# Feed-forward on one Trainium2 core: both lanes side by side in the first product, one PSUM bank per chunk

## The chip, the cores and the metric

The kernel runs on one core of one Trainium2 chip. The metric is device time in microseconds for one execution, taken as the median of several runs. A core has five engines with instruction streams of their own: TensorE (PE in the rows, with its weight loads as PEld), VectorE (DVE), ScalarE (ACT), GpSimd (POOL) and SyncE (SP, which only issues DMAs here). They meet through semaphores alone. Matrix products land in PSUM, which has 8 banks of 512 float32 columns by 128 partitions.

## The reference

Sixteen rows of a batch, each 256 tokens by 256 features, go through four layers. The change touches only the end of the third and what stands around it:

```python
h = _ln(x) * g2 + beta2                    # normalise each token over its 256 features
ff = _gelu2(h @ W1 + b1) @ W2 + b2         # 256 -> 1024 -> 256, gelu2(x) = x * sigmoid(1.702 x)
x = x + ff
# last layer: each group of four features is rotated by two angles of the row (theta, phi)
```

## The kernel before

The program is a chain of stages: conditioning, the first two layers, attention, and `feed_forward`, which runs from about 732 us to the end of the span. Only `feed_forward` (from line 1350) is changed.

Float32 products are made of three products of a high and a low part: `matmul3` (lines 377 to 381) issues high x high, high x low and low x high into the same accumulation, each a matmul with a weight load of its own. A tile with `_part` in its name holds the two parts; ACT writes the high part with a copy (rounded to fp32r), DVE writes the low part by a subtraction.

The 16 rows of the batch are taken in 8 pairs; the two rows of a pair are called lanes (`LANES` = 2). Each engine runs the same three-step shape, `turns`: `prepare` for both lanes of pair 0, then for each pair `work(i, next_)`, in which `next_` prepares the next pair at a place that each engine chooses for itself.

For one lane, *prepare* is: DVE takes statistics of the tokens (line 1472 on); POOL raises the variance to -1/2 (`c_rs`, line 1529); DVE normalises (`normalised`, line 1484); PE turns the result with 4 transposes (line 1414); ACT applies g2 and beta2 (line 1445, two instructions of 256 columns) and copies the high part (line 1450); DVE subtracts the low part (`low`, line 1491). POOL also adds the second bias to x in that time (line 1531), after `norm`.

For one pair, *work* on PE is: first product of lane 0 (48 matmuls of 256 columns: 8 chunks m of 128 hidden units, 2 depths k, 3 parts), first product of lane 1 (48 more), second product of lane 0 (48 matmuls of 256 columns), the 4 transposes of the next pair's lane 0, second product of lane 1 (48), the 4 transposes of the next pair's lane 1. Each lane has four PSUM banks. Two chunks share a bank, so that ACT is told once per bank (`ff_mm`), applies gelu in two instructions of 256 columns (line 1458), then copies the 512 columns to the high part (line 1462), and DVE subtracts (line 1501). PE waits for that (`ff_lo`) per pair of chunks, in the second product. DVE then adds the product to x (`c_x`, line 1512, semaphore `x5`), and POOL rotates the lane in six instructions (lines 1543 to 1552); SP stores it.

The order that matters around the change: on DVE, before the pair's loop body ends, the subtractions of lane 0, `normalised` of the next lane 0, the subtractions of lane 1, `normalised` of the next lane 1, then x5 and `low` of lane 0, x5 and `low` of lane 1. On POOL: power, wait for `norm`, bias of the next lane 0; the same for the next lane 1; then the rotations of the present pair. PE's first product of a lane waits only for that lane's `h_lo`.

Of the kernel before, what the change touches and what calls it, by code (L numbers as in the profile page):

```python
# [13 lines left out]
F32 = mybir.dt.float32  # L14
# [1335 lines left out]
def feed_forward(nc, a, t, ps, out):  # L1350
# [4 lines left out]
    BANKS = FC // 2  # L1355
    PAIRS = B // LANES
    with ExitStack() as ctx:  # L1357
        def per_lane(name, shape, dt=F32):
            return [ctx.enter_context(nc.sbuf_tensor(f"{name}{l}", shape, dt)) for l in range(LANES)]
# [2 lines left out]
            return ctx.enter_context(nc.semaphore(name))  # L1362

        norm = per_lane("c_norm", [P, TC, D])
        h = per_lane("c_h", [P, DC, S])
        h_part = per_lane("c_h_part", [P, 2, DC, S], F32R)
        act_ = per_lane("c_act", [P, FC, S])
        a_part = per_lane("c_act_part", [P, 2, FC, S], F32R)
# [14 lines left out]
        def bank(l, j):  # L1383
            return ps[:, BANKS * l + j, :]
# [23 lines left out]
        @block.tensor  # L1408
        def _(pe):
            def prepare(i, l):  # L1410
                pe.wait_ge(s["norm"], LANES * i + (l + 1))
                for c in range(DC):
                    for r in range(TC):
                        last = pe.transpose(bank(l, 1)[:, c * S + r * P:c * S + (r + 1) * P], norm[l][:, r, c * P:(c + 1) * P],  # L1414
                                            t["ident"][:, :])
                last.then_inc(s["normT"], 1)

            def work(i, next_):
                n = [LANES * i + (l + 1) for l in range(LANES)]
                for l in range(LANES):  # L1420
                    pe.wait_ge(s["h_lo"], n[l])
                    for m in range(FC):
                        for k in range(DC):
                            last = matmul3(pe, bank(l, m // 2)[:, (m % 2) * S:(m % 2 + 1) * S], parts(w1, k, m * P, (m + 1) * P),
                                           parts(h_part[l], k, 0, S), k == 0, k == DC - 1)
                        if m % 2:
                            last.then_inc(ff_mm, 1)
                for l in range(LANES):
                    for c in range(TC):
                        for k in range(FC):  # L1430
                            if c == 0 and k % 2 == 0:
                                pe.wait_ge(ff_lo, BANKS * LANES * i + (BANKS * l + k // 2 + 1))
                            last = matmul3(pe, bank(l, 0)[:, c * D:(c + 1) * D], parts(a_part[l], k, c * P, (c + 1) * P),
                                           parts(w2, k, 0, D), k == 0, k == FC - 1)
                    last.then_inc(s["out_mm"], 1)
                    next_(l)
            turns(pe, prepare, work)

        @block.scalar
        def _(act):  # L1440
            def prepare(i, l):
                n = LANES * i + (l + 1)
                act.wait_ge(s["normT"], n)
                for c in range(DC):
                    last = act.activation(h[l][:, c, :], bank(l, 1)[:, c * S:(c + 1) * S], ACT.Identity,  # L1445
                                          bias=vecs[:, VEC["beta2"] + c:VEC["beta2"] + c + 1],
                                          scale=vecs[:, VEC["g2"] + c:VEC["g2"] + c + 1])
                last.then_inc(s["h"], 1)
                act.wait_ge(s["h"], n)
                act.activation(h_part[l][:, 0, :, :], h[l][:, :, :], ACT.Copy).then_inc(s["h_hi"], 1)  # L1450

            def work(i, next_):
                for l in range(LANES):
                    for j in range(BANKS):
                        n = BANKS * LANES * i + (BANKS * l + j + 1)
                        act.wait_ge(ff_mm, n)
                        for m in (2 * j, 2 * j + 1):
                            last = act.activation(act_[l][:, m, :], bank(l, j)[:, (m % 2) * S:(m % 2 + 1) * S],  # L1458
                                                  ACT.Gelu_apprx_sigmoid, bias=vecs[:, VEC["ff_b1"] + m:VEC["ff_b1"] + m + 1])
                        last.then_inc(ff_act, 1)  # L1460
                        act.wait_ge(ff_act, n)
                        act.activation(a_part[l][:, 0, 2 * j:2 * j + 2, :], act_[l][:, 2 * j:2 * j + 2, :],  # L1462
                                       ACT.Copy).then_inc(ff_hi, 1)
                for l in range(LANES):
                    next_(l)
            turns(act, prepare, work)

        @block.vector
        def _(dve):
            def statistics(i, l):  # L1470
                for r in range(TC):
                    last = dve.bn_stats(bn[l][:, r, :], t["x3"][:, bass.ds(LANES * i + l, 1), r, :].rearrange("p o d -> p (o d)"))  # L1472
                last.then_inc(s["own"], 1)
                wait_apart(dve, s["own"], 2 * LANES * i + (2 * l + 1))
                for r in range(TC):
# [12 lines left out]
            def low(i, l):  # L1488
                n = LANES * i + (l + 1)
                dve.wait_ge(s["h_hi"], n)  # L1490
                dve.tensor_tensor(h_part[l][:, 1, :, :], h[l][:, :, :], h_part[l][:, 0, :, :].bitcast(F32),  # L1491
                                  ALU.subtract).then_inc(s["h_lo"], 1)

            def work(i, more):
                if more:
                    for l in range(LANES):
                        statistics(i + 1, l)
                for l in range(LANES):
                    for j in range(BANKS):
                        dve.wait_ge(ff_hi, BANKS * LANES * i + (BANKS * l + j + 1))  # L1500
                        dve.tensor_tensor(a_part[l][:, 1, 2 * j:2 * j + 2, :], act_[l][:, 2 * j:2 * j + 2, :],  # L1501
                                          a_part[l][:, 0, 2 * j:2 * j + 2, :].bitcast(F32), ALU.subtract).then_inc(ff_lo, 1)
                    if more:
                        normalised(i + 1, l)
                for l in range(LANES):
                    n = LANES * i + (l + 1)
                    dve.wait_ge(s["out_mm"], n)
                    dve.wait_ge(s["x4b"], n)
                    if not more:

                        dve.wait_ge(s["rotated"], LANES * (i - 1) + (l + 1))
                    dve.tensor_tensor(x5[l][:, :, :], bank(l, 0).rearrange("p (c d) -> p c d", c=TC), x4(i, l),  # L1512
                                      ALU.add).then_inc(s["x5"], 1)
                    if more:
                        low(i + 1, l)

            for step in (statistics, normalised, low):
                for l in range(LANES):
                    step(0, l)
            with dve.Fori(0, PAIRS - 1) as i:  # L1520
                work(i, True)
            work(PAIRS - 1, False)

        @block.gpsimd
        def _(pool):
# [89 lines left out]
```

## Time and profile before

| what | us |
|---|---|
| median of 3 runs (lowest, highest) | 944.07 (943.11, 945.72) |
| the profiled execution: its time, its span | 943.05, 941.3 |
| PE busy in the span | 793.2 (84%) |
| DVE, ACT, POOL busy | 642.8, 600.6, 593.4 |
| first product's matmuls, 768 of 256 columns (lines 379 to 381, `c_h_part`), busy | 74.2 + 73.4 + 73.4 |
| second product's matmuls, as many (`c_act_part`), busy | 73.0 + 72.5 + 72.4 |

The span is the time from the first to the last instruction of the profiled execution; 1.75 us of its time lie outside. Busy times of PE count overlapping matmuls with their modelled ends, so the distance from the start of one matmul to the start of the next is the better price of one, and the rows further down are read that way. A timeline row shows its start, its length, the engine, the line, the operation, the tiles written and read, the shape and how many instructions it merges; what stands in square brackets is the engine's idle time before it and who ended it.

### The profile page before, as it was taken

The numbers are of one execution on the slowest core, as the hardware profiler recorded it, in microseconds if no ns is written. First come the engines' busy times: TensorE is split into PE (matmuls) and PEld (weight loads), VectorE is DVE, ScalarE is ACT, GpSimd is POOL, SyncE is SP. The second block draws the span as 40 slices with busy tenths as digits, with TensorE's granted clock in tenths as the row PEclk, the third lists the DMA queues.
The fourth block names the chain that finished last, engine by engine and source line by source line (L and its number), as shares of the span: only waits on it lengthen the run. The fifth ranks groups of instructions, "written<-read, shape, count | busy, mean of one in ns | idle before, by whom it ended". The sixth has DMA issues, their size and how long they took to land. (4 is left out here: it accounts for less than half of the span.)

```text
span 941.3 us, 20923 instructions
## 1 busy us (share of the span) xinstructions
PE 793.2 (84%) x5813; PEld 667.0 (71%) x5814; DVE 642.8 (68%) x2184; ACT 600.6 (64%) x1282; POOL 593.4 (63%) x464
## 2 busy tenths in 40 slices
PE   3669878879737787998989889988988799999996
PEld 2658667667535566777667677766765699999996
DVE  4367998998726476888768778777876545555542
ACT  2036555556316586898868788887877556666662
POOL 1134665666576586878877787887872256666653
PEclk9589989899968899999989999999999799999999
DMA  8610111000049988999998999999980000000000
GB/s 280 192 34 21 39 46 42 25 24 24 13 156 268 270 229 254 273 275 273 286 263 249 260 278 267 273 272 278 267 251 2 1 23 22 23 22 22 22 17 28
DMA packets 125761, 137.99 MB, mean 147 GB/s; under 512 B 12748, under 2 KB 115060, under 8 KB 125588
## 3 DMA queue, kind: packets, MB, share of 16 engines
q1 hardware_dynamic: 123668, 133.26, 48.7%
q10 hardware_dynamic: 1728, 3.15, 1.0%
q0 software_dynamic: 320, 1.05, 0.3%
q8 instruction: 21, 0.34, 0.2%
q14 instruction: 24, 0.20, 0.1%
HBM read 112.48 MB, written 21.00 MB: 142 GB/s over the span
## 5 line engine op out<-in xcount | busy, mean ns | idle before, releaser
L1332 POOL TENSOR_TENSOR b_bias<-b_bias,b_mask_sum 128x1024 f32<-128x1024 f32 x128 | 302.0, 2381 | 92.5 <-DMA b_bias<-in_fside_Bx16xSxS 89.5
L1182 ACT ACTIVATE b_prob<-b_prob,b_lowest 128x256 f32<-128x256 f32 x512 | 223.1, 504 | 8.6 <-DVE b_lowest L1268 8.6
L1268 DVE CUSTOM_DVE_ANT_0 b_prob<-ps,b_bias 128x256 f32<-128x256 f32 x512 | 190.6, 420 | 11.9 <-PE ps L1087 6.1
L1100 PE MATMUL ps<-ident,b_prob 128*128 128x128 f32 x1024 | 162.6, 282 | 15.1 <-ACT b_prob L1182 9.5
L1100 PEld LDWEIGHTS ps<-ident,b_prob 128*128 128x128 f32 x1024 | 128.7, 145 | 46.7 <-issue 14.6
L1087 PE MATMUL ps<-b_k_stack,b_q_stack 96*128 96x512 f32 x256 | 122.7, 482 | 39.9 <-DMA b_q_stack<-q_rows 33.3
L1189 ACT ACTIVATE b_pT<-ps 128x512 f32<-128x512 f32 x160 | 95.4, 596 | 67.3 <-PE ps L1100 64.7
L1276 DVE COPY b_pT<-ps 128x512 f32<-128x512 f32 x96 | 66.0, 687 | 36.3 <-PE ps L1100 36.0
L1087 PEld LDWEIGHTS ps<-b_k_stack,b_q_stack 96*128 96x128 f32 x256 | 50.5, 198 | 45.4 <-issue 33.9
L379 PE MATMUL ps<-c_h_part,w_ff 128*128 128x256 f32 x256 | 74.2, 290 | 0.8 <-DVE c_h_part L1491 0.8
L381 PE MATMUL ps<-c_h_part,w_ff 128*128 128x256 f32 x256 | 73.4, 287 | 0.0
L380 PE MATMUL ps<-c_h_part,w_ff 128*128 128x256 f32 x256 | 73.4, 287 | 0.0
L379 PE MATMUL ps<-w_ff,c_act_part 128*128 128x256 f32 x256 | 73.0, 285 | 0.0
L381 PE MATMUL ps<-w_ff,c_act_part 128*128 128x256 f32 x256 | 72.5, 283 | 0.0
L380 PE MATMUL ps<-w_ff,c_act_part 128*128 128x256 f32 x256 | 72.4, 283 | 0.0
L1114 PE MATMUL ps<-b_pT,b_v 128*32 128x256 f32 x1024 | 70.0, 392 | 0.6 <-DVE b_ctx L1288 0.6
L1501 DVE TENSOR_TENSOR c_act_part<-c_act,c_act_part 128x512 fp32r<-128x512 f32 x64 | 47.3, 740 | 30.7 <-ACT c_act_part L1462 29.8
L578 ACT ACTIVATE a_f<-a_v,shift,scale 128x256 f32<-128x256 f32 x64 | 35.1, 595 | 38.5 <-DVE a_v L701 38.4
L1445 ACT ACTIVATE c_h<-ps,vecs 128x256 f32<-128x256 f32 x32 | 16.4, 561 | 67.2 <-PE ps L1414 67.2
L1531 POOL TENSOR_TENSOR x<-x,rows 128x512 f32 (+1 forms) x16 | 23.6, 1477 | 52.5 <-DVE c_norm L1484 52.5
L1458 ACT ACTIVATE c_act<-ps,vecs 128x256 f32<-128x256 f32 x128 | 53.0, 465 | 1.6 <-PE ps L381 1.5
L759 POOL TENSOR_TENSOR a_st<-a_st,halves 128x1 f32<-128x1 f32 x32 | 24.6, 768 | 44.6 <-DVE a_st L692 44.6
(201 smaller groups left out, 2066.7 us busy)
## 6 DMA issues: line engine op xcount, KB each, us to landing
b_bias<-in_fside_Bx16xSxS SPq DMA_DIRECT2D x64, 1024.0 KB, 7.8
b_k_stack<-k_rows SPq DMA_DIRECT2D x192, 64.0 KB, 3.1
b_q_stack<-q_rows SPq DMA_DIRECT2D x96, 128.0 KB, 5.9
k_rows<-b_k SPq DMA_DIRECT2D x16, 512.0 KB, 6.0
q_rows<-b_q SPq DMA_DIRECT2D x16, 512.0 KB, 3.5
x_lane<-in_x SPq DMA_DIRECT2D x16, 256.0 KB, 2.7
out<-c_rot SPq DMA_DIRECT2D x16, 256.0 KB, 2.1
b_x_rows<-x SPq DMA_DIRECT2D x15, 256.0 KB, 6.7
```

The costliest lines, as they stand in the source:

```text
L379: pe.matmul(out, lhs[0], rhs[0], start=first, stop=False)
L380: pe.matmul(out, lhs[0], rhs[1], start=False, stop=False)
L381: return pe.matmul(out, lhs[1], rhs[0], start=False, stop=last)
L1087: pe.matmul(ps[:, S_BANK + x % 4, :], q_stack[:, pair, c * P:(c + 1) * P], k_stack[:, pair, :, :].rearrange("p j s -> p (j s)"), start=Tru ...
L1100: last = pe.transpose(ps[:, T_BANK + x % 2, j * P:(j + 1) * P], prob[:, x % NP_, j * P:(j + 1) * P], t["ident"][:, :])
L1114: last = pe.matmul(ps[VW * h:VW * (h + 1), V_BANK, 0:S], v_ones[l][:, kc, g * GH + h, :], pT[:, x // GU % 2, h, kc, :], start=(kc == 0), s ...
L1182: act.activation(prob[:, r, j * S:(j + 1) * S], prob[:, r, j * S:(j + 1) * S], ACT.Exp, bias=lowest[:, r, j:j + 1], scale=-1.0).then_inc(e ...
L1189: act.activation(pT[:, x // GU % 2, 2 * p:2 * p + 2, :, c * P:(c + 1) * P], ps[:, T_BANK + x % 2, :].rearrange("p (j c q) -> p j c q", j=2 ...
L1268: dve.tensor_tensor_reduce(prob[:, r, j * S:(j + 1) * S], ps[:, S_BANK + x % 4, j * S:(j + 1) * S], bias[:, g, 2 * p + j, c, :], -1.0, 3.0 ...
L1276: dve.tensor_copy(pT[:, x // GU % 2, 2 * p:2 * p + 2, :, c * P:(c + 1) * P], ps[:, T_BANK + x % 2, :].rearrange("p (j c q) -> p j c q", j= ...
L1332: pool.tensor_tensor(bias[:, g, :, c, :], bias[:, g, :, c, :], mask_sum[l][:, c:c + 1, :].to_broadcast([P, GH, S]), ALU.add).then_inc(bias ...
L1458: last = act.activation(act_[l][:, m, :], bank(l, j)[:, (m % 2) * S:(m % 2 + 1) * S], ACT.Gelu_apprx_sigmoid, bias=vecs[:, VEC["ff_b1"] + ...
```

## The change

The first product is made for both lanes at once. `c_h`, `c_h_part`, `c_act` and `c_act_part` become one tile for both lanes, with the lanes side by side in the 512 columns. A chunk m is then 6 matmuls of 512 columns into bank m, all 8 banks in turn; there are 48 such matmuls for a pair. ACT applies gelu to one chunk in one instruction of 512 columns, copies it, and DVE subtracts it; all three are told chunk by chunk. The second product keeps its 96 matmuls of 256 columns and writes to banks 0 and 1; the first product of the next pair waits there for `x5` of either lane. Both lanes of the next pair are turned (into banks 2 and 3) after the second product of lane 0. DVE runs `normalised` for both lanes after all 8 subtractions, and both `low` after x5 of lane 0.

```diff
-                for l in range(LANES):
-                    pe.wait_ge(s["h_lo"], n[l])
-                    for m in range(FC):
-                        for k in range(DC):
-                            last = matmul3(pe, bank(l, m // 2)[:, (m % 2) * S:(m % 2 + 1) * S], parts(w1, k, m * P, (m + 1) * P),
-                                           parts(h_part[l], k, 0, S), k == 0, k == DC - 1)
-                        if m % 2:
-                            last.then_inc(ff_mm, 1)
+                pe.wait_ge(s["h_lo"], LANES * i + LANES)
+                for m in range(FC):
+                    if m < LANES:
+                        pe.wait_ge(s["x5"], LANES * i + (m + 1))
+                    for k in range(DC):
+                        last = matmul3(pe, ps[:, m, :], parts(w1, k, m * P, (m + 1) * P), parts(h_part, k, 0, LANES * S),
+                                       k == 0, k == DC - 1)
+                    last.then_inc(ff_mm, 1)
                 for l in range(LANES):
                     for c in range(TC):
+                        at = l * S + c * P
                         for k in range(FC):
-                            if c == 0 and k % 2 == 0:
-                                pe.wait_ge(ff_lo, BANKS * LANES * i + (BANKS * l + k // 2 + 1))
-                            last = matmul3(pe, bank(l, 0)[:, c * D:(c + 1) * D], parts(a_part[l], k, c * P, (c + 1) * P),
+                            if l == 0 and c == 0:
+                                pe.wait_ge(ff_lo, FC * i + (k + 1))
+                            last = matmul3(pe, ps[:, OUT_BANK + l, c * D:(c + 1) * D], parts(a_part, k, at, at + P),
                                            parts(w2, k, 0, D), k == 0, k == FC - 1)
                     last.then_inc(s["out_mm"], 1)
-                    next_(l)
+                    if l == 0:
+                        for lane in range(LANES):
+                            next_(lane)
...
-                for l in range(LANES):
-                    for j in range(BANKS):
-                        n = BANKS * LANES * i + (BANKS * l + j + 1)
-                        act.wait_ge(ff_mm, n)
-                        for m in (2 * j, 2 * j + 1):
-                            last = act.activation(act_[l][:, m, :], bank(l, j)[:, (m % 2) * S:(m % 2 + 1) * S],
-                                                  ACT.Gelu_apprx_sigmoid, bias=vecs[:, VEC["ff_b1"] + m:VEC["ff_b1"] + m + 1])
-                        last.then_inc(ff_act, 1)
...
+                for m in range(FC):
+                    n = FC * i + (m + 1)
+                    act.wait_ge(ff_mm, n)
+                    act.activation(act_[:, m, :], ps[:, m, :], ACT.Gelu_apprx_sigmoid,
+                                   bias=vecs[:, VEC["ff_b1"] + m:VEC["ff_b1"] + m + 1]).then_inc(ff_act, 1)
+                    act.wait_ge(ff_act, n)
+                    act.activation(a_part[:, 0, m, :], act_[:, m, :], ACT.Copy).then_inc(ff_hi, 1)
...
-                for l in range(LANES):
-                    for j in range(BANKS):
-                        dve.wait_ge(ff_hi, BANKS * LANES * i + (BANKS * l + j + 1))
...
-                    if more:
+                for m in range(FC):
+                    dve.wait_ge(ff_hi, FC * i + (m + 1))
+                    dve.tensor_tensor(a_part[:, 1, m, :], act_[:, m, :], a_part[:, 0, m, :].bitcast(F32),
+                                      ALU.subtract).then_inc(ff_lo, 1)
+                if more:
+                    for l in range(LANES):
                         normalised(i + 1, l)
...
-                    if more:
-                        low(i + 1, l)
-
+                    if more and l == 0:
+                        for lane in range(LANES):
+                            low(i + 1, lane)
+
+            dve.sem_inc(s["x5"], LANES)
...
-                    pool.wait_ge(s["x5"], n)
+                    pool.wait_ge(s["x5"], n + LANES)
```

## Rows read from the trace of the kernel before

**Rows 1.** Busy time by stretch: length, PE, PEld, DVE, ACT, POOL, PEclk, DMA share, GB/s

```profile
735.40:745.70 10.30, 7.08 (x30) 6.28 (x31) 6.46 (x18) 6.06 (x10) 3.89 (x4) 0.50 0.00 0
...
814.70:838.60 23.90, 23.90 (x203) 23.90 (x202) 12.54 (x27) 15.60 (x31) 14.20 (x16) 1.00 0.06 22
```

**Rows 2.** Timeline of PE where second product, transposes and next first product meet

```profile
812.06 0.28 PE L381 MATMUL ps<-w_ff,c_act_part 128*128 128x256 f32 x1
...
814.22 0.28 PE L381 MATMUL ps<-w_ff,c_act_part 128*128 128x256 f32 x1
814.35 0.60 PE L1414 MATMUL ps<-ident,c_norm 128*128 128x128 f32 x4
814.70 0.36 PE L379 MATMUL ps<-c_h_part,w_ff 128*128 128x256 f32 x1
```

**Rows 3.** Timeline of PE in attention: fp32r products, a score of 512 columns, transposes

```profile
323.95 0.28 PE L381 MATMUL ps<-b_x,w_Wk 128*128 128x256 f32 x1
324.06 0.40 PE L1087 MATMUL ps<-b_k_stack,b_q_stack 96*128 96x512 f32 x1
324.30 0.27 PE L1100 MATMUL ps<-ident,b_prob 128*128 128x128 f32 x1
...
502.46 0.28 PE L381 MATMUL ps<-w_Wo,b_c 128*128 128x256 f32 x1
502.58 0.41 PE L1087 MATMUL ps<-b_k_stack,b_q_stack 96*128 96x512 f32 x1
502.82 0.38 PE L1100 MATMUL ps<-ident,b_prob 128*128 128x128 f32 x2
```

**Rows 4.** Timeline of PE: first product at clock 0.50; plain float32 products of the first layers

```profile
742.30 0.41 PE L379 MATMUL ps<-c_h_part,w_ff 128*128 128x256 f32 x1
...
743.37 0.41 PE L381 MATMUL ps<-c_h_part,w_ff 128*128 128x256 f32 x1
...
72.61 3.62 PE L515 MATMUL ps<-a_f,w_sr_w 128*128 128x256 f32 x16
76.07 1.89 PE L515 MATMUL ps<-a_f,w_W_in 128*128 128x256 f32 x8
```

**Rows 5.** Timeline of all engines where the feed-forward begins

```profile
735.40 0.73 DVE L1484 TENSOR_SCALAR c_norm<-x,c_mv,c_rs 128x256 f32<-128x256 f32 x2
...
738.17 0.73 DVE L1484 TENSOR_SCALAR c_norm<-x,c_mv,c_rs 128x256 f32<-128x256 f32 x2 [2.04 <-POOL c_rs L1529]
...
740.85 0.29 PEld L379 LDWEIGHTS ps<-c_h_part,w_ff 128*128 128x128 f32 x1 [1.18 <-DVE c_h_part L1491]
...
741.82 1.28 ACT L1458 ACT_TABLE_LOAD   x1
741.83 0.69 DVE L1491 TENSOR_TENSOR c_h_part<-c_h,c_h_part 128x512 fp32r<-128x512 f32 x1 [1.03 <-ACT c_h_part L1450]
```

**Rows 6.** Timelines of ACT and DVE: gelu, copy, subtraction, next lane's normalising

```profile
799.67 0.82 ACT L1458 ACTIVATE c_act<-ps,vecs 128x256 f32<-128x256 f32 x2
800.52 0.63 ACT L1462 ACTIVATE c_act_part<-c_act 128x512 fp32r<-128x512 f32 x1
801.06 0.82 ACT L1458 ACTIVATE c_act<-ps,vecs 128x256 f32<-128x256 f32 x2
...
799.79 0.69 DVE L1501 TENSOR_TENSOR c_act_part<-c_act,c_act_part 128x512 fp32r<-128x512 f32 x1 [0.70 <-ACT c_act_part L1462]
800.40 0.73 DVE L1484 TENSOR_SCALAR c_norm<-x,c_mv,c_rs 128x256 f32 x2
```

**Rows 7.** Timeline of POOL: the power for the next lane 1

```profile
802.99 1.15 POOL L1529 TENSOR_TENSOR c_rs<-c_rv,halves 128x2 f32<-128x2 f32 x1
```

**Rows 8.** Timelines of ACT and DVE after the transposes of a next lane

```profile
814.98 1.02 ACT L1445 ACTIVATE c_h<-ps,vecs 128x256 f32<-128x256 f32 x2 [4.51 <-PE ps L1414]
...
814.66 0.69 DVE L1512 TENSOR_TENSOR c_x<-ps,x 128x512 f32<-128x512 f32 x1 [3.22 <-PE ps L381]
816.70 0.83 DVE L1491 TENSOR_TENSOR c_h_part<-c_h,c_h_part 128x512 fp32r<-128x512 f32 x1 [1.35 <-ACT c_h_part L1450]
```

More of the change, by code:

```diff
@@ L1354, in feed_forward @@
     w2 = t["ff"][:, :, DC * FF:].rearrange("p h (k m) -> p h k m", m=D)
-    BANKS = FC // 2
+    OUT_BANK, NORM_BANK = 0, LANES
     PAIRS = B // LANES
@@ L1364, in feed_forward @@
         norm = per_lane("c_norm", [P, TC, D])
[L1365 to L1368, printed above, removed]
+        h = ctx.enter_context(nc.sbuf_tensor("c_h", [P, DC, LANES * S], F32))
+        h_part = ctx.enter_context(nc.sbuf_tensor("c_h_part", [P, 2, DC, LANES * S], F32R))
+        act_ = ctx.enter_context(nc.sbuf_tensor("c_act", [P, FC, LANES * S], F32))
+        a_part = ctx.enter_context(nc.sbuf_tensor("c_act_part", [P, 2, FC, LANES * S], F32R))
         x5 = per_lane("c_x5", [P, TC, D])
@@ L1381, in feed_forward, with tokens @@
         stored = [sem(f"c_stored{l}") for l in range(LANES)]
-        def bank(l, j):
-            return ps[:, BANKS * l + j, :]
+        def tokens(l):
+            return slice(l * S, (l + 1) * S)
         def x4(i, l):
@@ L1413, in prepare @@
                     for r in range(TC):
-                        last = pe.transpose(bank(l, 1)[:, c * S + r * P:c * S + (r + 1) * P], norm[l][:, r, c * P:(c + 1) * P],
-                                            t["ident"][:, :])
+                        last = pe.transpose(ps[:, NORM_BANK + l, c * S + r * P:c * S + (r + 1) * P],
+                                            norm[l][:, r, c * P:(c + 1) * P], t["ident"][:, :])
                 last.then_inc(s["normT"], 1)
             def work(i, next_):
-                n = [LANES * i + (l + 1) for l in range(LANES)]
@@ L1444, in prepare @@
                 for c in range(DC):
-                    last = act.activation(h[l][:, c, :], bank(l, 1)[:, c * S:(c + 1) * S], ACT.Identity,
+                    last = act.activation(h[:, c, tokens(l)], ps[:, NORM_BANK + l, c * S:(c + 1) * S], ACT.Identity,
                                           bias=vecs[:, VEC["beta2"] + c:VEC["beta2"] + c + 1],
@@ L1449, in prepare @@
                 act.wait_ge(s["h"], n)
-                act.activation(h_part[l][:, 0, :, :], h[l][:, :, :], ACT.Copy).then_inc(s["h_hi"], 1)
+                act.activation(h_part[:, 0, :, tokens(l)], h[:, :, tokens(l)], ACT.Copy).then_inc(s["h_hi"], 1)
             def work(i, next_):
-                for l in range(LANES):
-                    for j in range(BANKS):
-                        n = BANKS * LANES * i + (BANKS * l + j + 1)
-                        act.wait_ge(ff_mm, n)
-                        for m in (2 * j, 2 * j + 1):
-                            last = act.activation(act_[l][:, m, :], bank(l, j)[:, (m % 2) * S:(m % 2 + 1) * S],
-                                                  ACT.Gelu_apprx_sigmoid, bias=vecs[:, VEC["ff_b1"] + m:VEC["ff_b1"] + m + 1])
-                        last.then_inc(ff_act, 1)
-                        act.wait_ge(ff_act, n)
-                        act.activation(a_part[l][:, 0, 2 * j:2 * j + 2, :], act_[l][:, 2 * j:2 * j + 2, :],
-                                       ACT.Copy).then_inc(ff_hi, 1)
+                for m in range(FC):
[5 more added lines that the diff above has]
+                    act.activation(a_part[:, 0, m, :], act_[:, m, :], ACT.Copy).then_inc(ff_hi, 1)
                 for l in range(LANES):
@@ L1490, in low @@
                 dve.wait_ge(s["h_hi"], n)
-                dve.tensor_tensor(h_part[l][:, 1, :, :], h[l][:, :, :], h_part[l][:, 0, :, :].bitcast(F32),
+                dve.tensor_tensor(h_part[:, 1, :, tokens(l)], h[:, :, tokens(l)], h_part[:, 0, :, tokens(l)].bitcast(F32),
                                   ALU.subtract).then_inc(s["h_lo"], 1)
@@ L1511, in work @@
                         dve.wait_ge(s["rotated"], LANES * (i - 1) + (l + 1))
-                    dve.tensor_tensor(x5[l][:, :, :], bank(l, 0).rearrange("p (c d) -> p c d", c=TC), x4(i, l),
+                    dve.tensor_tensor(x5[l][:, :, :], ps[:, OUT_BANK + l, :].rearrange("p (c d) -> p c d", c=TC), x4(i, l),
                                       ALU.add).then_inc(s["x5"], 1)
-                    if more:
-                        low(i + 1, l)
+                    if more and l == 0:
+                        for lane in range(LANES):
+                            low(i + 1, lane)
+            dve.sem_inc(s["x5"], LANES)
             for step in (statistics, normalised, low):
```

2 lines of the change are left out of this document (removed).

## The prediction

> **What bounds the kernel now.** I read the busy time by stretch first, and only for the feed-forward, since nothing else is touched. A pair takes 23.90 us, PE is busy in all of it at a granted clock of 1.00, while ACT works 15.60, POOL 14.20 and DVE 12.54 us of it [rows 1]. So PE's own issue sets the period. The timeline of PE shows what it is made of: from 812.06 to 814.22 lie 18 matmuls, 0.120 us from start to start; four transposes hold PE for some 0.43 us, 0.35 until the next product starts and 0.08 by which that first matmul is longer than the others (0.36 against 0.28); nothing stalls between second product, transposes and the next first product [rows 2]. Worked out: 192 x 0.120 + 2 x 0.43 = 23.90 us, which is the period. So a gain can only come from fewer PE microseconds, and a loss only from a wait that PE does not have now or from the ends of the stage.
>
> **Part 1, the wide first product.** Per pair 96 matmuls of 256 columns (96 x 0.120 = 11.52 us) become 48 of 512. What one of those costs is the question on which the sum hangs. The feed-forward has none, but attention does: the score product, also fp32r, has 512 columns. After products that go at 0.12 us (502.46 to 502.58) it holds PE from 502.58 to 502.82, 0.24 us; after products at 0.11 us (323.95 to 324.06) from 324.06 to 324.30, again 0.24 [rows 3]. That is two products of 256, not less. Is the excess over the clock a fixed addition for each matmul, which 512 columns would pay once for twice the work? At clock 0.50 the first product goes at (743.37 - 742.30)/5 = 0.214 us [rows 4], and half of that is 0.107, so at full clock 0.013 us is added that half clock does not have: no fixed charge, rather a limit on how fast fp32r columns arrive, and a limit of that kind grows with the columns. Plain float32 of 256 columns goes at (76.07 - 72.61)/16 = 0.216 us [rows 4], which is 0.214 plus next to nothing; it takes twice the time for its columns and is under that limit. I take 0.241 for the wide matmul: 48 x 0.241 = 11.57 us, +0.05 us a pair, +0.4 in 8 pairs. Bounds: a start is read to 0.01, so 0.23 to 0.25, which against twice 0.120 gives 8 x 48 x 0.01 = 3.8 us either way; the far row, 0.216 of plain float32, gives 8 x 48 x (0.216 - 0.240) = -9.2 us. I take a value near the middle, because the second product's 0.120 is known to three digits over 18 distances and the wide one is twice it within the reading.
>
> The Trainium skill says otherwise. TensorE: Matmul & The Clock Gate, section Back-to-back issue gap, gives one matmul at full clock as columns / 2.4 + 2.5 ns: 109 ns for 256 and 216 ns for 512. The trace agrees for plain float32 (0.216 for twice 256) and disagrees for the fp32r products of this stage (0.120 for 256). By the rule the sum below would be 9.2 - 0.4 = some 9.6 us lower; it is a rival below, at the price of the float32 rows.
>
> **Part 2, the weight loads and gelu.** Half of the first product's weight loads go. They lie under the matmuls already, so nothing. On ACT a chunk is one gelu of 512 instead of two of 256 (0.82 us for two, [rows 6]); its price has no row, it lies between half, 0.41, and 0.82, and I take 0.68 (one start-up less, of about 0.14). ACT's period for 512 columns is now 801.06 - 799.67 = 1.39 us [rows 6] and would be some 1.25; PE delivers a chunk each 6 x 0.241 = 1.45, so ACT keeps pace. The table load for gelu (1.28 us) begins 0.02 us after ACT's copy of h and long before a product is there [rows 5]; with the new order it lies in ACT's idle time during the second product.
>
> **Part 3, the second product right behind.** Now lane 0's second product has the whole first product of lane 1 between itself and its last gelu. After the change it starts at once. Call E its start. The last wide matmul ends at about E + 0.16 (0.28 long, started 0.12 before, as in [rows 2]); then 0.03 to ACT (814.98 after 814.95), 0.68, 0.03, the copy 0.63, 0.03, the subtraction 0.69, and as much again to the weight load, 0.03 [rows 2, 6, 8]: E + 2.28. PE wants chunk 7 after 20 x 0.120 = E + 2.40. It fits by 0.12; with a gelu of 0.82 it is 0.02 late, 0.2 us in 8 pairs. I take nothing, and keep that end.
>
> **Part 4, the next rows turned earlier.** PE's 8 transposes and the wait for both `norm` now come ahead of lane 1's second product, and behind that wait stand its 48 matmuls. On DVE `normalised` of lane 0 moves behind lane 1's subtractions, so both stand together: the first starts 0.61 us after the last subtraction started and takes 0.73 [rows 6], so it ends at E + 2.25 - 0.69 + 0.61 + 0.73 = E + 2.90. POOL does lane 1's power only after it has added lane 0's bias, which waits for lane 0's `norm`; now nothing lies in between to hide that. The same sequence stands alone in the trace at the start of the stage: normalising ends at 736.13 for lane 0 and at 738.90 for lane 1, 2.77 us apart [rows 5]. So lane 1 is ready at E + 5.67, and its transposes' weights can go at E + 5.70. PE asks after 48 matmuls and three transposes, E + 5.76 + 0.33 = E + 6.09. Slack 0.39; cost nothing while DVE is idle meanwhile, as it should be.
>
> Then h: lane 0's low part ends (816.70 + 0.83) - 814.35 = 3.18 us after its transposes began [rows 2, 8], lane 1's one ACT turn (1.02 + 0.63 + 0.03, [rows 6, 8]) later, E + 10.6. The next first product begins at E + 11.52 + 0.87 = E + 12.4: hidden by 1.8. Behind `low` of lane 1 on DVE waits x5 of lane 1, which cannot start before E + 12.5 anyway. It ends 815.35 - 814.35 = 1.00 us after PE left the second product [rows 2, 8]; the wait that is added for it stands before chunk 1, whose weights go after 5 x 0.24 = 1.2 us. Hidden by 0.2. POOL's rotations move with x5 and keep some 9 us free in a pair [rows 1].
>
> **Part 5, the first pair.** The first product now needs both lanes. PE begins it at 740.85, with lane 0's low part; lane 1's ends at 741.83 + 0.69 = 742.52, so it would begin at 742.55: 1.70 us later, with nothing beside it [rows 5]. The clock is at 0.50 until 745.70 [rows 1], so a part of the late start is either given back (if the clock rises at the same instant, 2.8 us at half clock are left in place of 4.5, and 1.7/2 = 0.85 returns) or not. I take 1.7, and 0.9 to 2.6 as its bounds, the latter if the clock rises by as much later. The last pair's order after its first product is the same as now.
>
> **The sum.** +0.4 (part 1) + 0 + 0 + 0 + 1.7 = +2.1 us. Against the profiled execution's own 943.05 (941.3 span and 1.75 around) that is 945.2. The runs' median is 944.07, 1.0 above the profiled one; on it the forecast is 946.2 us. From the parts' bounds: 944.07 - 3.8 + 0.9 = 941.2 to 944.07 + 3.8 + 0.2 + 2.6 = 950.7. About 0.3% (2.8 us) is what a measurement of this kernel can tell from no change, so the forecast is no change, on the slow side.
>
> **The rivals.**
> 1. *The wide matmul saves the whole excess.* Its price is 0.216, the float32 row's: 944.07 - 9.2 + 1.7 = 936.6 us. For it: half clock shows no excess [rows 4], so the limit may be the weight load of 128 columns, which would hide behind 512. Against it: the score product's 0.24, behind which an already loaded transpose waits [rows 3]. 7 in 100.
> 2. *A fixed addition after all.* 0.107 + 0.107 + 0.013 = 0.227: 944.07 - 384 x 0.013 + 1.7 = 940.8 us. For it: only that scores are single matmuls between other kinds. 10 in 100.
> 3. *The distance of all products changes with the new places in SBUF.* Key products go at 0.11 against 0.12 [rows 2, 3], and no row says why. If second products fell to 0.114, the most that 0.11 can stand for, and wide ones to 0.23: 944.07 - 768 x 0.006 - 3.8 + 1.7 = 937.4. 5 in 100.
> 4. *Slower: the chain through POOL comes late.* If POOL's power is disturbed as in mid-stage, lane 1's normalising is ready not 2.77 but (802.99 + 1.15 + 0.03 + 0.73) - 801.13 = 3.77 us after lane 0's [rows 6, 7]: E + 6.7, 0.6 after PE asks, in each of 7 pairs, +4.2: 944.07 + 2.1 + 4.2 = 950.4 us. It decides from 0.39 us of disturbance on. For it: power took 1.15 us mid-stage, and the sequence now runs once a pair. Against it: what runs beside it mid-stage is a DVE subtraction, and here DVE has nothing between the two normalisings. 13 in 100, with the gelu chain of part 3 counted in.
>
> The Trainium skill bears on the fourth: SBUF — State Buffer, section Who interferes with whom, says that a DVE instruction with two SBUF inputs shuts out a GpSimd instruction that reads SBUF, and the subtraction is one. By that rule POOL is undisturbed here, and the price stays nothing; no run here has yet shown it for this order.
>
> **How the numbers follow.** Forecast 65 in 100, of which the upper ends of the wide matmul's price and of the late clock make about 17 slower than 946.9, and the rest is no change. Faster: 7 + 8 (most of the second) + 5 = 20; slower: 13 + 17 = 30; no change: 50. Predicted is 946.2 us. For 8 in 10 the range takes in the second rival and most of the fourth, and leaves out the first and part of the third: 940.0 to 950.5.
>
> **What would show it.** Right: wide matmuls 0.24 us apart, the distance from table load to table load still about 23.9 us, PE without idle time before the transposes of lane 1 and in the second product, and the first wide matmul some 1.7 us later after the last attention instruction. Wrong: wide matmuls 0.216 or 0.227 apart (rivals 1 and 2), second products under 0.12 (3), idle time of PE ended by `c_norm` line of DVE or by `c_act_part` in each pair (4).

## The result: faster by half a percent, outside the range

| | us, median (lowest, highest) | runs |
|---|---|---|
| before | 942.45 (939.68, 945.72) | 14 |
| changed | 937.54 (933.66, 941.30) | 14 |

The medians differ by 4.9 us. The ratio is 0.9944 with a 95% interval of 0.9926 to 0.9962, which is 3.6 to 7.0 us less; here and below it is not the quotient of the two medians, and differs from that by up to 0.0015. No change at 946.2 us had been forecast, with a range from 940.0 to 950.5. The forecast stood on a median of 944.07 us for the kernel before, from 3 runs; 14 runs give 942.45.

The profiled execution of the changed kernel took 934.42 us, with a span of 932.7. The start of its feed-forward and one pair, read as in [rows 1] (length, then PE, PEld, DVE, ACT, POOL, PEclk, DMA share, GB/s):

```profile
731.30:741.00 9.70, 5.46 (x16) 3.99 (x17) 5.38 (x14) 4.85 (x8) 3.89 (x4) 0.50 0.00 0
741.00:760.00 19.00, 19.00 (x124) 17.38 (x123) 8.36 (x14) 13.51 (x22) 5.58 (x7) 1.00 0.00 1
783.30:806.60 23.30, 23.30 (x154) 21.41 (x154) 13.35 (x27) 15.09 (x24) 13.52 (x17) 1.00 0.06 23
```

A pair now takes 23.3 us (23.28 between two table loads of ACT) where it took 23.90, and PE is still busy in all of it. The bound did not move; PE has less to do. The timeline of PE shows where, in the wide product (matmuls of 512 columns; eight rows are left out):

```profile
815.66 0.39 PE L380 MATMUL ps<-c_h_part,w_ff 128*128 128x512 f32 x1
...
817.70 0.39 PE L380 MATMUL ps<-c_h_part,w_ff 128*128 128x512 f32 x1
```

Nine distances make (817.70 - 815.66)/9 = 0.227 us for 512 columns, where two products of 256 took 0.240 [rows 2]. The second product stays at 0.120.

Counted from the first transpose of the feed-forward to its last matmul, the stage took 197.1 us before and 193.4 after: 3.7 us less. That is inside the interval of the measured gain. Both ends are read at the start of an instruction.

### The profile page after: what moved, and what is told of

It is laid out like the page before. It is cut to its first block and busy times, and to the rows that moved or that the text cites. A ratio compares the mean times of both kernels' runs of the same rounds, so it can differ in the third digit from the quotient of the medians.

```text
span 932.7 us, 20107 instructions
## 1 busy us (share of the span) xinstructions
PE 788.2 (85%) x5429; PEld 646.4 (69%) x5430; DVE 646.3 (69%) x2184; ACT 595.2 (64%) x1218; POOL 588.6 (63%) x464
## 3 DMA queue, kind: packets, MB, share of 16 engines
q10 hardware_dynamic: 1728, 3.15, 1.2%
## 5 line engine op out<-in xcount | busy, mean ns | idle before, releaser
L1498 DVE TENSOR_TENSOR c_act_part<-c_act,c_act_part 128x512 fp32r<-128x512 f32 x64 | 52.1, 828 | 31.1 <-ACT c_act_part L1461 31.1
L1531 POOL TENSOR_TENSOR x<-x,rows 128x512 f32 (+1 forms) x16 | 20.6, 1285 | 66.5 <-DVE c_norm L1482 66.5
L1458 ACT ACTIVATE c_act<-ps,vecs 128x512 f32<-128x512 f32 x64 | 44.2, 690 | 25.5 <-PE ps L381 25.2
L379 PE MATMUL ps<-c_h_part,w_ff 128*128 128x512 f32 x128 | 50.8, 397 | 2.6 <-DVE c_h_part L1489 2.6
L759 POOL TENSOR_TENSOR a_st<-a_st,halves 128x1 f32<-128x1 f32 x32 | 24.6, 768 | 44.2 <-DVE a_st L692 44.2
L380 PE MATMUL ps<-c_h_part,w_ff 128*128 128x512 f32 x128 | 50.5, 394 | 0.0
L381 PE MATMUL ps<-c_h_part,w_ff 128*128 128x512 f32 x128 | 50.3, 393 | 0.0
L380 PEld LDWEIGHTS ps<-w_ff,c_act_part 128*128 128x128 f32 x256 | 49.1, 192 | 0.3
```

What stands on the lines that cost most here:

```text
L1498: dve.tensor_tensor(a_part[:, 1, m, :], act_[:, m, :], a_part[:, 0, m, :].bitcast(F32), ALU.subtract).then_inc(ff_lo, 1)
```

## The experiments

All but the traces of the kernel before are variants of the changed kernel; their lines are numbered by their own files. Theory A: the gain is the wide matmul, 0.227 against 0.240. Rival B: it comes from the new order, from ACT's single gelu, or from the stages before the feed-forward.

**The changed kernel again**, on the chip of three variants.

> The changed kernel once more, on the chip of the next three. From the two traces the feed-forward, first transpose to last matmul, went from 197.1 to 193.4 us, so 3.7 us of the gain lie there; what the medians show beyond it (4.9) would be scatter of the stages before. Theory A (the gain is the wide matmul's 0.227 us against 2 x 0.120): 0.996 of before, wide matmuls 0.227 apart. Rival B (a part of the gain comes from the stages before the feed-forward, since the program is shorter): the time from the start to the feed-forward's first transpose is again some 5 us shorter than in the trace of before.

Measured: 935.95 us, before 940.62, ratio 0.9965 (0.9944 to 0.9987). Wide matmuls at 0.227 and the stage at 193.3 us, as theory A has it. The feed-forward's first transpose stood at 732.6 us, 3.6 earlier than the 736.2 in the trace of before, so rival B's part about the earlier stages was still open.

**The kernel before, twice more**, for the time ahead of the stage.

> The kernel before, profiled once more, for the time from the start to the feed-forward's first transpose. It was 736.2 us in the first trace of before, and 731.3 to 738.1 in the eight traces of kernels with the wide product or variants of it, which do not differ from it ahead of the feed-forward. Theory (the stages before only scatter): anywhere in 731 to 738. Rival (they are slower in the kernel before): 736 or more, in both of these looks.

> The same once more, as in the look before it: anywhere in 731 to 738 if the stages before only scatter, 736 or more again if they are slower in the kernel before. The feed-forward itself, first transpose to last matmul, at 197.1 us in both.

Measured: first transposes at 737.4 and 733.9 us; the stage 197.1 and 197.3 us.

```profile
733.89 1.11 PE L1414 MATMUL ps<-ident,c_norm 128*128 128x128 f32 x4 [4.27 <-DVE c_norm L1484]
```

That is the second of the two traces, PE's timeline. One of the two is below 736, so what was expected of the rival did not hold; the three traces of before (736.2, 737.4, 733.9) average 735.8, the nine of the changed kernel and its variants 734.0, with a scatter from 731.3 to 738.1. Three against nine do not separate 1.8 us from scatter of this size. What repeats is the stage, to 0.2 us in either kernel; a part of its 3.7 us is the clock of the first pair, which does not repeat in the variants (see part 5 below).

**Halves: the new order without the wide product.**

```diff
-                    for k in range(DC):
-                        last = matmul3(pe, ps[:, m, :], parts(w1, k, m * P, (m + 1) * P), parts(h_part, k, 0, LANES * S),
-                                       k == 0, k == DC - 1)
+                    for l in range(LANES):
+                        for k in range(DC):
+                            last = matmul3(pe, ps[:, m, l * S:(l + 1) * S], parts(w1, k, m * P, (m + 1) * P),
+                                           parts(h_part, k, l * S, (l + 1) * S), k == 0, k == DC - 1)
```

> The changed kernel with each chunk of the first product made as two times 6 matmuls of 256 columns, one lane after the other; all else, the new order, the gelu of 512 and the banks, stays. Theory A (a fixed addition of some 0.013 us for each matmul, paid half as often): matmuls 0.120 apart, the pair at 23.9 us, the feed-forward some 5 us longer than with the wide product, the whole at before + 1 to 2 us (ratio 1.001 to 1.002). Rival B (the new order or the one gelu brought the gain): the time stays at the changed kernel's, ratio 0.995.

Measured: 939.69 us, ratio 0.9986 (0.9959 to 1.0013). The whole is 3.7 us slower than the changed kernel's 935.95 on the same chip; against before, 1.001 to 1.002 were expected, and 1.002 lies outside the interval. The stage takes 198.3 us, 5.0 more than with the wide product and 1.1 more than before the change. Stretch and PE's timeline:

```profile
780.00:803.90 23.90, 23.90 (x202) 23.90 (x201) 13.29 (x26) 15.04 (x24) 13.48 (x16) 1.00 0.06 22
```

```profile
799.82 0.28 PE L380 MATMUL ps<-c_h_part,w_ff 128*128 128x256 f32 x1
...
802.58 0.28 PE L379 MATMUL ps<-c_h_part,w_ff 128*128 128x256 f32 x1
```

23 distances make 0.120, and the pair is back at 23.90 with everything else of the change in place. So the whole gain of a pair is the wide matmul; new order and single gelu bring none. In the same place 256 columns cost 0.120 and 512 cost 0.227: the second 256 columns cost 0.107, which is 256 columns at 2.4 GHz, and 0.013 are paid once. The gain is 8 x 48 x 0.013 = 5.0 us. Each of these matmuls has a weight load of its own, so a price for each matmul and a price for each load are not told apart.

**384 and 128 columns.**

```diff
-                    for k in range(DC):
-                        last = matmul3(pe, ps[:, m, :], parts(w1, k, m * P, (m + 1) * P), parts(h_part, k, 0, LANES * S),
-                                       k == 0, k == DC - 1)
+                    for lo, hi in ((0, 384), (384, 512)):
+                        for k in range(DC):
+                            last = matmul3(pe, ps[:, m, lo:hi], parts(w1, k, m * P, (m + 1) * P),
+                                           parts(h_part, k, lo, hi), k == 0, k == DC - 1)
```

> The changed kernel with each chunk's 512 columns made as 384 and 128, so 96 matmuls for a pair as before the change. Theory A (fixed addition of 0.013 us whatever the columns, the rest columns at 2.4 GHz): 0.173 us for 384 columns and 0.067 for 128, the chunk at 1.44 us, the pair at 23.9. Rival C (no fixed addition; a matmul takes at least the load of the next weights, some 0.12, and 0.013 is only what 512 pay for another reason): 0.173 or less for 384 but 0.107 to 0.12 for 128, the chunk at 1.7 us, the pair at 25.8 us, 15 to 20 us more in all.

Measured: 960.67 us in one run, the pair at 26.22 us, the stage 24.6 us longer than the changed kernel's. PE's timeline:

```profile
800.01 0.33 PE L380 MATMUL ps<-c_h_part,w_ff 128*128 128x384 f32 x1
...
800.90 0.22 PE L379 MATMUL ps<-c_h_part,w_ff 128*128 128x128 f32 x1
800.96 0.27 PE L380 MATMUL ps<-c_h_part,w_ff 128*128 128x128 f32 x1
...
801.41 0.27 PE L381 MATMUL ps<-c_h_part,w_ff 128*128 128x128 f32 x1
```

128 columns go at (801.41 - 800.96)/4 = 0.11, not 0.067: theory A's fixed price does not hold there, and the pair is near rival C's 25.8 us, not at theory A's 23.9. Rival C's reason, the load of the next weights, was not tested at this width. 384 columns go at (800.90 - 800.01)/5 = 0.178, 0.005 dearer than 0.160 + 0.013; why is not shown. Since 128 columns take 0.11 and 256 take 0.120, halving the columns would save next to nothing here, while doubling them did save.

**A transpose behind each wide chunk**, to see what made the score product dear.

```diff
                     last.then_inc(ff_mm, 1)
+                    if m < FC - 1:
+                        pe.transpose(ps[:, FC - 1, 0:P], t["ident"][:, :], t["ident"][:, :])
```

> The changed kernel with one extra transpose of the identity into bank 7 behind each of the chunks 0 to 6, where bank 7 is free: a wide fp32r matmul followed by a float32 transpose, as the score products of attention are, whose 0.24 us the prediction took for the wide matmul's price. Theory D (the score's 0.24 holds a surcharge for the change to another kind of matmul): the distance from the wide matmul to the transpose, with the 0.028 us that a matmul behind a transpose starts early, is some 0.24 where wide matmuls are 0.227 apart; 56 transposes cost 56 x (0.109 + 0.014) = 6.9 us. Rival E (the score is dearer for its 96 rows or its operands): the distance is 0.227 to 0.229, 56 x 0.109 = 6.1 us.

Measured: 943.87 us in one run, the pair at 24.25 us, so 0.97 more for 7 transposes: 0.138 for one, nearer to theory D's 0.123 than to 0.109, and above both. PE's timeline:

```profile
815.10 0.39 PE L381 MATMUL ps<-c_h_part,w_ff 128*128 128x512 f32 x1
815.33 0.27 PE L1428 MATMUL ps<-ident 128*128 128x128 f32 x1
815.36 0.47 PE L379 MATMUL ps<-c_h_part,w_ff 128*128 128x512 f32 x1
...
816.83 0.27 PE L1428 MATMUL ps<-ident 128*128 128x128 f32 x1
```

From transpose to transpose lie 816.83 - 815.33 = 1.50 us for six wide matmuls and one transpose; with 0.109 for the transpose, as was expected (four hold PE for 0.43 by [rows 2]), that leaves 0.232 for a wide one. But transposes are not needed for that. In the changed kernel itself the first six wide matmuls behind the second product, with no transpose between, cost as much, and only the later ones 0.227:

```profile
809.28 0.40 PE L379 MATMUL ps<-c_h_part,w_ff 128*128 128x512 f32 x1
...
810.67 0.39 PE L379 MATMUL ps<-c_h_part,w_ff 128*128 128x512 f32 x1
```

(810.67 - 809.28)/6 = 0.232, and 0.230 to 0.232 in the other steady pairs. So what these runs show is a surcharge of some 0.005 us on the first six wide matmuls behind matmuls of another kind. Theory D has the direction right, but the wide matmul in front of a transpose takes 0.22 to 0.24 from chunk to chunk, some 0.23 in the mean, not 0.24. A score product stands alone among other kinds: in the trace of before, 60 scores come right behind an fp32r product and go straight on to a transpose, and of these 27 take 0.23 us, 28 take 0.24 and 5 take 0.25, 0.236 in the mean. One of 0.23:

```profile
423.73 0.39 PE L1087 MATMUL ps<-b_k_stack,b_q_stack 96*128 96x512 f32 x1
423.96 0.38 PE L1100 MATMUL ps<-ident,b_prob 128*128 128x128 f32 x2
```

Of the 0.009 between that mean and 0.227, some 0.005 are the surcharge; the rest stays open, and rival E, the score's 96 rows or its operands, is not excluded for it.

**Half the weight columns.**

```diff
-                    for k in range(DC):
-                        last = matmul3(pe, ps[:, m, :], parts(w1, k, m * P, (m + 1) * P), parts(h_part, k, 0, LANES * S),
-                                       k == 0, k == DC - 1)
+                    for lo in (0, P // 2):
+                        for k in range(DC):
+                            last = matmul3(pe, ps[0:P // 2, m, :], parts(w1, k, m * P + lo, m * P + lo + P // 2),
+                                           parts(h_part, k, 0, LANES * S), k == 0, k == DC - 1)
```

> The changed kernel with each weight load of the first product cut to 64 columns: every wide matmul becomes two of 512 columns with 64 weight columns each, both into the lower 64 partitions of bank m, so the upper 64 hidden units of each chunk are left out of the computation. Theory F (the 0.013 us over 512 columns at 2.4 GHz belong to the load of 128 weight columns): a wide matmul falls to some 0.220 us or less. Rival G (they are a fixed price of an fp32r matmul): 0.227 as with 128 weight columns. The pair takes 96 x that + 12.4 us, so 33.5 against 34.2 us.

Measured: 1026.65 us in one run; the pair:

```profile
793.00:827.43 34.43, 34.43 (x202) 25.29 (x201) 13.03 (x26) 15.05 (x23) 13.21 (x16) 1.00 0.04 15
```

(34.43 - 12.39)/96 = 0.230 us for a wide matmul, with 12.39 for second product and transposes (23.28 - 48 x 0.227). The weight loads did get shorter, 0.13 us where 128 columns take 0.19:

```profile
811.53 0.13 PEld L381 LDWEIGHTS ps<-c_h_part,w_ff 128*64 128x64 f32 x1
```

This kernel leaves half of the hidden units out: the second 64 of a chunk overwrite the first. Theory F falls: fewer weight columns buy nothing. What the 0.013 is made of stays open.

**The next lane 1 turned late, as before the change.**

```diff
-                    if l == 0:
-                        for lane in range(LANES):
-                            next_(lane)
+                    next_(l)
...
-                    if more and l == 0:
-                        for lane in range(LANES):
-                            low(i + 1, lane)
+                    if more:
+                        low(i + 1, l)
```

> The changed kernel with the next lane 1 turned after its own second product, as before the change, and its low part after x5 of lane 1. The wide product needs both lanes. Theory (the change's second half is what makes the wide product pay): PE waits from the last transpose until lane 1's low part, 3.2 us after the transposes began, less their 0.4: 2.7 us in each of 7 pairs, 19 us in all, the pair at 26.0 us, ratio to before 1.015. Rival (another wait is behind it anyway): under 1 us a pair.

Measured: 972.10 us, ratio 1.0361 (1.0304 to 1.0417): more than twice the 1.5% expected. PE's timeline, then two stretches:

```profile
822.37 0.60 PE L1414 MATMUL ps<-ident,c_norm 128*128 128x128 f32 x4
825.69 0.79 PE L379 MATMUL ps<-c_h_part,w_ff 128*128 128x512 f32 x1 [2.71 <-DVE c_h_part L1487]
...
827.98 0.63 PE L381 MATMUL ps<-c_h_part,w_ff 128*128 128x512 f32 x1
828.41 0.57 PE L379 MATMUL ps<-c_h_part,w_ff 128*128 128x512 f32 x1
828.82 0.40 PE L380 MATMUL ps<-c_h_part,w_ff 128*128 128x512 f32 x1
```

```profile
800.00:827.90 27.90, 25.19 (x153) 22.70 (x152) 12.26 (x27) 15.16 (x23) 12.78 (x17) 0.93 0.05 19
852.90:859.20 6.30, 5.81 (x14) 4.57 (x15) 3.39 (x12) 2.40 (x4) 3.46 (x5) 0.50 0.12 42
```

The wait itself is the 2.7 us expected. But behind it the wide matmuls go at 0.43 us until some 828.4 and at 0.23 from 828.8 on: around or behind the pause the granted clock falls to 0.50, the lower of its two levels (1.2 and 2.4 GHz), in each of the 7 pairs, for some 3.4 us in six of them and for over 6 in one (second stretch). That pair takes 29.1 us and the others between table loads 27.7 to 27.9, not 26.0. The change's second half is worth some 4.6 us in such a pair; without it the wide product is a loss.

**Both powers before the biases on POOL; and chunk 0 of the first pair in halves.**

```diff
-                pool.wait_ge(s["ve"], n)
-                pool.tensor_tensor(rs[l][:, :], rv[l][:, :], t["halves"][:, 0:TC], ALU.pow).then_inc(s["rstd"], 1)
+                if l == 0:
+                    for lane in range(LANES):
+                        pool.wait_ge(s["ve"], LANES * i + (lane + 1))
+                        pool.tensor_tensor(rs[lane][:, :], rv[lane][:, :], t["halves"][:, 0:TC], ALU.pow).then_inc(s["rstd"], 1)
```

> The changed kernel with POOL raising both lanes' variances to -1/2 before it adds either lane's bias. Theory (part 5 of the prediction: the late start of the first pair is the wait for lane 1, and 2 of its us are lane 0's bias addition on POOL): the time from lane 0's first transpose to the first product falls from 6.5 us to some 5.2, the pair stays at 23.28 us, so 1 to 1.3 us less than the changed kernel (ratio to before 0.993 to 0.995). Rival (ACT's turn of lane 1 sets the start): under 0.3 us less.

Measured: 936.53 us, ratio 0.9952 (0.9934 to 0.9970). From lane 0's first transpose to the first product it is 5.6 us (6.5 in the changed kernel), the pair 23.28; the stage 192.5 us, 0.8 to 0.9 less than the changed kernel's. POOL's bias for lane 0 now runs beside DVE's second normalising, which takes 1.67 us for the two instructions instead of 0.73. Of that only 0.26 us reaches the start, the time that ACT waits for lane 1's transposes behind its turn of lane 0; without it the start would come at some 5.4 (an estimate, 5.64 - 0.26), since until then ACT is busy with lane 0, a part of the rival's case:

```profile
734.95 1.26 POOL L1533 TENSOR_TENSOR x<-x,rows 128x512 f32<-128x512 f32 x1
735.02 1.67 DVE L1482 TENSOR_SCALAR c_norm<-x,c_mv,c_rs 128x256 f32<-128x256 f32 x2 [0.27 <-POOL c_rs L1531]
...
737.90 1.02 ACT L1447 ACTIVATE c_h<-ps,vecs 128x256 f32<-128x256 f32 x2 [0.26 <-PE ps L1414]
```

The second variant has the powers first as well, and PE's first pair stands outside its loop (the edit is shown in part):

```diff
-                pe.wait_ge(s["h_lo"], LANES * i + LANES)
+                first = isinstance(i, int) and i == 0
+                if not first:
+                    pe.wait_ge(s["h_lo"], LANES * i + LANES)
...
+                    pieces = (0, S, 2 * S) if first and m == 0 else (0, LANES * S)
+                    for lo, hi in zip(pieces, pieces[1:]):
+                        if first and m == 0:
+                            pe.wait_ge(s["h_lo"], lo // S + 1)
```

> The kernel with both powers first, and in the first pair alone chunk 0 of the first product in two halves of 256 columns, lane 0's half as soon as lane 0 is there. Theory: 6 matmuls of 0.213 us at half clock lie in the wait for lane 1, so 1 to 1.3 us less than with the powers alone, some 2.4 us less than the changed kernel, ratio to before about 0.992. Rival: the clock rises as much later as PE begins earlier at half clock, and nothing is gained over the powers alone.

Measured: 936.09 us, ratio 0.9955 (0.9932 to 0.9978). PE begins 3.9 us after its first transpose instead of 5.6, yet the stage is 192.1 us, only 0.35 shorter. The first matmul starts at 738.74, and PE's clock rises at some 744.4:

```profile
741.82 0.63 PE L379 MATMUL ps<-c_h_part,w_ff 128*128 128x512 f32 x1
...
743.96 0.62 PE L381 MATMUL ps<-c_h_part,w_ff 128*128 128x512 f32 x1
744.38 0.42 PE L379 MATMUL ps<-c_h_part,w_ff 128*128 128x512 f32 x1
744.64 0.39 PE L380 MATMUL ps<-c_h_part,w_ff 128*128 128x512 f32 x1
```

That is 5.7 us at the low clock, where the kernel with the powers alone had 3.1. It looks like the rival's case, but one trace each does not show it: in the trace of the kernel that turns lane 1 late, whose first product of the first pair is the changed kernel's, instruction by instruction, the clock stayed low for some 6 us from the first matmul on, where the changed kernel had 3.2:

```profile
740.92:746.50 5.58, 5.58 (x13) 4.42 (x14) 2.77 (x11) 1.82 (x4) 0.70 (x1) 0.50 0.00 0
```

Neither variant is told apart from the changed kernel by its time (935.95 us on this chip); their 0.8 to 0.9 and 1.2 to 1.3 us are seen in single traces.

## Why the prediction was wrong

**What bounds.** Right. PE set the period before and after, at 100% of a pair.

**Part 1, the price of the wide matmul: the step that failed.** It took 0.241, from the score product's 0.24 and from twice 0.120; 0.227 was measured, 8 x 48 x 0.014 = 5.4 us less. The prediction held that the excess over the clock is no fixed charge but a limit that grows with the columns; the second 256 columns cost 0.107 and bear no excess. Two errors lie in it. First, the row was read as the price of a matmul in a stream, while it was that of a single one among other kinds, where 0.005 of the difference are found again in the wide product and the rest is open (the transpose experiment). It also was read from two rows and to 0.01 us in a question of 0.013; the 60 rows of its kind have a mean of 0.236. Second, the argument from the half clock does not hold: that 256 columns go at 0.214 at half clock without any addition was taken to exclude a fixed addition at full clock. It does not. In the changed kernel half clock shows none for 512 columns either:

```profile
740.07 0.63 PE L381 MATMUL ps<-c_h_part,w_ff 128*128 128x512 f32 x1
740.49 0.63 PE L379 MATMUL ps<-c_h_part,w_ff 128*128 128x512 f32 x1
740.92 0.48 PE L380 MATMUL ps<-c_h_part,w_ff 128*128 128x512 f32 x1
741.24 0.40 PE L381 MATMUL ps<-c_h_part,w_ff 128*128 128x512 f32 x1
```

0.42 to 0.43 apart until 740.92, and at full clock 0.227 = 0.213 + 0.013. The second rival had just this price, 0.227, with 940.8 us, at 10 in 100. That is inside the stated range; the measured 937.54 lies outside it for the other causes too that stand under the sum. TensorE: Matmul & The Clock Gate of the Trainium skill, section Back-to-back issue gap, gives columns / 2.4 and a fixed part of 2.5 ns for an isolated matmul; in the streams measured here the fixed part is 13 ns for fp32r of 256 and 512 columns, and at 128 columns (0.11 us) the form fails.

**Part 2.** Gelu of 512 columns was put at 0.68 and takes 0.69 in the mean; ACT keeps pace. (The row gives the count and, behind the bar, busy us and mean ns, then the idle time before it.)

```profile
L1458 ACT ACTIVATE c_act<-ps,vecs 128x512 f32<-128x512 f32 x64 | 44.2, 690 | 25.5 <-PE ps L381 25.2
```

**Parts 3 and 4.** Right, to a tenth or two. The rows of one pair, then two of the waits of the whole stage (engine, line, waited for, us in total, times, longest):

```profile
796.90 0.28 PE L379 MATMUL ps<-w_ff,c_act_part 128*128 128x256 f32 x1
...
798.49 0.69 DVE L1498 TENSOR_TENSOR c_act_part<-c_act,c_act_part 128x512 fp32r<-128x512 f32 x1 [0.67 <-ACT c_act_part L1461]
799.10 0.73 DVE L1482 TENSOR_SCALAR c_norm<-x,c_mv,c_rs 128x256 f32 x2
800.02 1.29 POOL L1531 TENSOR_TENSOR x<-x,rows 128x512 f32 x1 [7.32 <-DVE c_norm L1482]
801.27 0.69 POOL L1529 TENSOR_TENSOR c_rs<-c_rv,halves 128x2 f32<-128x2 f32 x1
802.00 0.74 DVE L1482 TENSOR_SCALAR c_norm<-x,c_mv,c_rs 128x256 f32 x2 [2.17 <-POOL c_rs L1529]
802.66 1.04 PE L1414 MATMUL ps<-ident,c_norm 128*128 128x128 f32 x8
...
806.59 0.88 DVE L1489 TENSOR_TENSOR c_h_part<-c_h,c_h_part 128x512 fp32r<-128x512 f32 x1 [0.83 <-ACT c_h_part L1452]
```

```profile
DVE c_norm L1482 <- POOL c_rs L1529: 17.2, 8, 2.2
PE ps L1414 <- DVE c_norm L1482: 6.0, 2, 4.4
```

E, the start of the second product, is 796.90. The last subtraction of the gelu chain ends at 799.18, E + 2.28 as worked out, and PE wants it at E + 2.40. Normalising ends at E + 2.93 and E + 5.84 (2.90 and 5.67 in the prediction); DVE waits 2.2 us for POOL in every pair, and PE, which asks at E + 6.09, waits for it only twice, both at the start of the stage. Eight transposes go through in one piece. Lane 1's low part ends at 807.47, E + 10.6 as worked out. The fourth rival, a late chain through POOL, did not come: with DVE idle, bias and power take 1.29 and 0.69 us (1.15 for the power beside a subtraction in [rows 7]). The slack was 0.2 us, 0.39 in the prediction. SBUF — State Buffer of the Trainium skill, section Who interferes with whom, has a DVE instruction with two SBUF inputs contend with a GpSimd instruction that reads SBUF; none ran beside the power here, and the trace agrees: 0.69 us.

**Part 5.** Right in the size of the late start: the first product begins 1.8 us later behind the first transpose (6.47 against 4.67), 1.7 predicted.

```profile
731.30 1.12 PE L1414 MATMUL ps<-ident,c_norm 128*128 128x128 f32 x4 [4.37 <-DVE c_norm L1482]
...
736.95 0.69 DVE L1489 TENSOR_TENSOR c_h_part<-c_h,c_h_part 128x512 fp32r<-128x512 f32 x1 [1.03 <-ACT c_h_part L1452]
...
737.77 0.79 PE L379 MATMUL ps<-c_h_part,w_ff 128*128 128x512 f32 x1 [2.58 <-DVE c_h_part L1489]
```

The clock then rose 3.2 us after the first product began, where it had taken 4.8 [rows 1, 5], which gives half of 1.6 back. The prediction had that as an end of its range. It cannot be counted on: with the same first pair the kernel that turns lane 1 late stayed at the lower clock for some 6 us (above), so these 0.8 us are luck of the trace as far as the runs show. (The prediction's 2.8 and 4.5 us at half clock should be 3.15 and 4.85 by its rows; their difference, and so its 0.85, stands.)

**The sum as it came out.** -5.0 (wide matmul) + 1.8 (start) - 0.8 (clock) = -4.0, and the stage shows -3.7. With 0.227 in the prediction's own sum it would have said -3.3 us. The forecast was 8.7 us too high: 5.4 by the wide matmul's price, 0.8 by the clock (in the one trace), 1.6 by the median of before (944.07 from 3 runs, 942.45 from 14), and 0.9 are not located. Nor is it shown why the medians differ by 4.9 us and the stage by 3.7; scatter of the earlier stages is large enough for it.

## What to carry to other kernels

Where PE is busy all the time, ask what one matmul costs over its columns, and take that price from a stream of the same kind, not from single matmuls among other kinds. Here fp32r matmuls of 256 and of 512 columns cost their columns at 2.4 GHz plus 0.013 us, so 512 columns with the same weights save 5% of a product made in pieces of 256; at 128 and 384 columns this sum did not hold. Joining two lanes moves their dependences together as well: the next lanes have to be ready a whole product earlier, and where they were not, a pause of 2.7 us cost its length and some 2 us more by the lower clock.

## What the runs showed of the hardware that was not expected

- fp32r matmuls of 128, 256 and 512 columns go at 0.11, 0.120 and 0.227 us in the first product at granted clock 1.00; at 0.50, 256 and 512 columns go at 0.214 [rows 4] and 0.427 ((744.38 - 741.82)/6 in the kernel with chunk 0 in halves), with no addition to be seen.
- Cutting the weights from 128 to 64 columns did not make the matmul cheaper: 0.230 us.
- The first six wide matmuls behind matmuls of another kind, transposes or the second product, go at 0.232 instead of 0.227.
- With a pause of 2.7 us in each pair the granted clock fell to 0.50 for some 3.4 us in six pairs and for over 6 us in one; a pair paid 4.4 to 5.8 us for it.
- With the same instructions, the clock rose 3.2 us after the first product began in one trace and some 6 us after it in another.
